# A mixture-of-experts stage whose first product swaps its stationary and its moving operand

## The chip, the cores and the metric

The kernel runs on one core of one Trainium2 chip. The metric is the device time of one execution in microseconds; the median of several runs is compared, and one execution was recorded by the hardware profiler.

## The reference, cut to what matters

The reference is one decoder layer over 8 x 256 = 2048 tokens of width 512, in float32: an attention block with quantised weights, a long-convolution block, and a feed-forward block, each followed by a layer norm. The change lies in the feed-forward block. A gate picks 2 of 8 experts for each token; the token's row is scaled by its score, cast to bfloat16, and sent through the expert. A shared expert in float32 sees every token.

```python
xb = routed.astype(jnp.bfloat16)                 # rows of the chosen tokens, scaled
for e in range(NUM_EXPERTS):
    h = jax.nn.silu(xb @ w1e.T) * (xb @ w3e.T)   # 512 -> 256, twice
    oe = (h @ w2e.T).astype(routed.dtype)        # 256 -> 512
    out_r = out_r + jnp.where((expert_ids == e)[:, None], oe, 0.0)
out = out.at[token_idx].add(out_r)               # beside the shared expert's rows
```

## The kernel before

The layer goes through its blocks one after the other. In the last one, the rows of the chosen tokens are scattered to DRAM, sorted by expert, in regions of 128 rows. A schedule is made on the chip: a table of 39 slots (`SLOTS`, two for each of 16 token tiles and 7 spare), each of which is one tile of 128 rows with one expert. Which expert a slot has is known only at run time, so TensorE reads it from the table `exptab` into a register (`loaded`, L425): 13 slots in each of two loads ahead of the stage, the others one by one inside the first product of the slot before, from slot 25 on.

One slot s takes these steps, each on the engine named:

- SP loads the slot's rows to `slot_x` (up to 8 slots ahead); TensorE transposes them in four pieces of 128 columns (`transpose_slots`, L2110) and VectorE copies them to `xsT` (L1618).
- TensorE makes the first product (`up`, L2119): for each of the four pieces c of the 512 inputs, the stationary is `xsT` and the moving operand is the expert's 512 columns of `w13` (256 of w1 and 256 of w3). Rows of tokens come out, in one bank of PSUM.
- ScalarE takes the silu of the first 256 columns (`slot_silu`, L1006); VectorE multiplies it by the other 256 (`hidden`, L1626) into `hrow`, 128 tokens x 256 in bfloat16.
- TensorE transposes `hrow` in two pieces (`transpose_hidden`, L2131) and ScalarE copies them to `hT` (`hT_copy`, L1019).
- TensorE makes the second product (`down`, L2140) with `hT` as the stationary and the expert's `w2` as the moving operand; ScalarE copies the rows out (`y_copy`, L1012) and POOL places them in DRAM (L732). VectorE computes the places meanwhile (`y_rows`).

The order of the work is written out by hand for each engine. TensorE's order for iteration s of 41 is: transposes of slot s + 1, first product of slot s, transposes of the hidden rows of slot s - 1, second product of slot s - 2. Each engine waits with semaphores for the steps of the others.

Of the kernel before, what the change touches and what calls it, by code (L numbers as in the profile page):

```python
# [8 lines left out]
BF16 = mybir.dt.bfloat16  # L9
U32 = mybir.dt.uint32  # L10
I32 = mybir.dt.int32
ACT = mybir.ActivationFunctionType
AX = mybir.AxisListType

P = 128
# [6 lines left out]
E_N, HID = 8, 256  # L22
# [3 lines left out]
C = D // P  # L26
# [10 lines left out]
SLOTS = TOP * TILES + E_N - 1  # L37
# [7 lines left out]
def ds(i, n):  # L45
    return bass.ds(i, n)
# [101 lines left out]
def decoder_layer(nc, x, skip, ctx_t, wqkv_t, wproj_t, kpad, gate_t, ebias, w13_t, w2_t, sw13_t, sw2_t, out):  # L148
    stack = ExitStack()
    with stack:  # L150
        base = -(-nc.sbuf_base // 128) * 128

        def at(name, kb, shape, dt):
            return nc.alloc_sbuf_tensor_at(name, shape, dt, offset=base + int(kb * KB))

        def sem(name):
            return stack.enter_context(nc.semaphore(name))
# [34 lines left out]
        identb = at("identb", 200.5, [P, P], BF16)  # L192
# [28 lines left out]
        w13 = at("w13", 128, [P, E_N, C, 2 * HID], BF16)  # L221
# [44 lines left out]
        xsT = at("xsT", 105, [P, 2, C, P], BF16)  # L266
        silu = at("silu", 107, [P, 3, HID], F32)
        hT = at("hT", 110, [P, 3, 2, P], BF16)
# [1 line left out]
        yg = at("yg", 96, [P, 8, TOP, D], BF16)  # L270
        dest = at("dest", 200.75, [P, GROUPS * GT * TOP], F32)
        spare_row = at("spare_row", 200.875, [P, SLOTS], F32)
        hrow = at("hrow", 117, [P, 3, HID], BF16)
        spare, y_row = at("spare", 86.5625, [P, 8], F32), at("y_row", 86.59375, [P, 8], U32)
        y2 = at("y2", 0, [P, 4, D], F32)
        orow = at("orow", 120, [P, 4, D], F32)
# [12 lines left out]
        def bank(i):  # L289
            return ps[:, i, :]  # L290

        def bank_bf(i):
            return ps[:, i, :].bitcast(BF16)
# [39 lines left out]
            "rows_ready", "dest_ready", "xs_zeroed", "schedule_ready", "y_row_ready"))  # L333
        scattered = [sem("scattered%d" % a) for a in range(RING // TOP)]
        rows_in = [sem("rows_in%d" % a) for a in range(8)]
        xsT_ready, xsT_copied, up_ready, silu_ready, h_ready, hT_ready, hT_copied, down_ready, y_ready = (sem(n) for n in (
            "xsT_ready", "xsT_copied", "up_ready", "silu_ready", "h_ready", "hT_ready", "hT_copied", "down_ready", "y_ready"))
        ys_placed = [sem("ys_placed%d" % a) for a in range(4)]
        sum_ready, y2_ready, yvar_ready, yrstd_ready, ynmr_ready, out_ready = (sem(n) for n in (
            "sum_ready", "y2_ready", "yvar_ready", "yrstd_ready", "ynmr_ready", "out_ready"))  # L340
# [19 lines left out]
        def early_bank(pos):  # L360
            return bank((0, 1, 2, LOGITS)[pos % 4])
# [7 lines left out]

        def up_bank(s):  # L370
            return bank(2 + s % 2)

        def hT_bank(s):
            return bank_bf(4 + s % 2 * 3)[:, 0:HID]

        def down_bank(s):
            return bank(5 + s % 2)
# [43 lines left out]
        CHUNK = 13  # L421

        def loaded(engine, table, first, n, most):

            return list(nc.values_load_multi_w_load_instructions(  # L425
                table[0:1, first:first + n], engines=[engine], min_val=0, max_val=most,
                skip_runtime_bounds_check_because="both tables are sums of counts made on the chip, within bounds")[1])
# [323 lines left out]
        def _(act):  # L751
# [249 lines left out]
            def slot_silu(s):  # L1001
                act.wait_ge(up_ready, s + 1)
                if s >= 3:

                    act.wait_ge(h_ready, s - 2)
                nc.scalar.activation(silu[:, s % 3, :], up_bank(s)[:, 0:HID], ACT.Silu).then_inc(silu_ready, 1)  # L1006

            def y_copy(s):
                act.wait_ge(down_ready, s + 1)
                if s >= 4:  # L1010
                    act.wait_ge(ys_placed[s % 4], 16 * (s // 4))
                nc.scalar.activation(slot_y[:, s % 4, :], down_bank(s), ACT.Copy).then_inc(y_ready, 1)  # L1012

            def hT_copy(s):
                act.wait_ge(hT_ready, s + 1)
                if s >= 3:

                    act.wait_ge(down_ready, s - 2)
                nc.scalar.activation(hT[:, s % 3, :, :].rearrange("p c n -> p (c n)"), hT_bank(s),  # L1019
                                     ACT.Copy).then_inc(hT_copied, 1)  # L1020

            for s in range(SLOTS + 2):
                if s < SLOTS:
                    slot_silu(s)
                if 1 <= s <= SLOTS:
                    hT_copy(s - 1)
                if s >= 2:
                    y_copy(s - 2)

# [12 lines left out]
        def _(dve):  # L1042
# [578 lines left out]
            def hidden(s):  # L1621
                dve.wait_ge(silu_ready, s + 1)
                if s >= 3:

                    dve.wait_ge(hT_ready, s - 2)
                nc.vector.tensor_tensor(hrow[:, s % 3, :], silu[:, s % 3, :],  # L1626
                                        up_bank(s)[:, HID:2 * HID], ALU.mult).then_inc(h_ready, 1)

            def y_rows(s):
# [11 lines left out]
            for s in range(SLOTS):  # L1641
                if s + 1 < SLOTS:
                    xsT_copy(s + 1)
                y_rows(s)
                hidden(s)
# [20 lines left out]
        def _(pe):  # L1666
# [422 lines left out]
            for pos in range(EARLY):  # L2089
                if pos >= 4:  # L2090
                    pe.wait_ge(early_added, pos - 3)
                for hc in range(2):
                    last = nc.tensor.matmul(early_bank(pos), hsT[:, hc, pos * P:(pos + 1) * P], sw2[:, hc, :],
                                            start=hc == 0, stop=hc == 1)
# [3 lines left out]
            experts = loaded(mybir.EngineType.PE, exptab, 0, CHUNK, E_N - 1)  # L2098
# [6 lines left out]
            def transpose_slots(s):  # L2105
                pe.wait_ge(rows_in[s % 8], 16 * (s // 8 + 1))
                if s >= 2:
                    pe.wait_ge(xsT_copied, s - 1)
                for c in range(C):
                    last = nc.tensor.transpose(xsT_bank(s)[:, c * P:(c + 1) * P], slot_x[:, s % 8, c * P:(c + 1) * P],  # L2110
                                               identb[:, :])
                last.then_inc(xsT_ready, 1)

            def up(s):
                pe.wait_ge(xsT_copied, s + 1)
                if s >= 2:
                    pe.wait_ge(h_ready, s - 1)
                for c in range(C):
                    last = nc.tensor.matmul(up_bank(s), xsT[:, s % 2, c, :], w13[:, ds(experts[s], 1), c, :].squeeze(1),  # L2119
                                            start=c == 0, stop=c == C - 1)  # L2120
                    if c == 2 and 2 * CHUNK <= s + 1 < SLOTS:

                        experts.extend(loaded(mybir.EngineType.PE, exptab, s + 1, 1, E_N - 1))
                last.then_inc(up_ready, 1)

            def transpose_hidden(s):
                pe.wait_ge(h_ready, s + 1)
                if s >= 2:
                    pe.wait_ge(hT_copied, s - 1)
                for hc in range(HID // P):  # L2130
                    last = nc.tensor.transpose(hT_bank(s)[:, hc * P:(hc + 1) * P], hrow[:, s % 3, hc * P:(hc + 1) * P],  # L2131
                                               identb[:, :])
                last.then_inc(hT_ready, 1)

            def down(s):
                pe.wait_ge(hT_copied, s + 1)
                if s >= 2:
                    pe.wait_ge(y_ready, s - 1)
                for hc in range(HID // P):
                    last = nc.tensor.matmul(down_bank(s), hT[:, s % 3, hc, :],  # L2140
                                            w2[:, ds(experts[s], 1), hc, :].squeeze(1), start=hc == 0,
                                            stop=hc == HID // P - 1)
                last.then_inc(down_ready, 1)

            transpose_slots(0)
            for s in range(SLOTS + 2):
                if s + 1 < SLOTS:
                    transpose_slots(s + 1)
                if s < SLOTS:
                    up(s)  # L2150
                if 1 <= s <= SLOTS:
                    transpose_hidden(s - 1)
                if s >= 2:
                    down(s - 2)

# [61 lines left out]
```

## Time and profile before

| what | value |
|---|---|
| median of 3 runs | 726.25 us (724.95 to 727.15) |
| the profiled execution's time | 725.0 us |
| its span, first to last instruction | 723.2 us |
| mean granted clock of TensorE | 0.943 of 2.4 GHz |
| stage of the slot tiles | about 611 to 677 us of the span |
| TensorE busy (matmul, weight load) | 86%, 62% of the span |
| VectorE, ScalarE, POOL busy | 77%, 55%, 52% |

Busy shares are of the whole span; the stage that the change touches is a tenth of it and is read by itself in the rows below. In those rows PE is TensorE's matmuls, PEld its weight loads, DVE is VectorE, ACT is ScalarE. A matmul's recorded duration holds the way through the array, so that matmuls in a stream overlap in the records: what they cost is the distance of their starts.

### The profile page before, as it was taken

To read this page: it belongs to the slowest core of one execution; us is meant where nothing else is said; L and a number is where in the kernel's file an instruction comes from. 1 tells how busy PE (TensorE), PEld (TensorE's weight loads), DVE (VectorE), ACT (ScalarE), POOL (GpSimd) and SP (SyncE) were. 2 spreads that over 40 slices of the span, in tenths; PEclk is the share of its full clock that TensorE was granted. 3 is DMA by queue.
4 is the path that set the end of the run, shared out by engine and by line. 5 is a ranking of instruction groups with operands and counts; after the bars stand their busy time and mean duration, and the time that the engine had idled before them with its cause. 6 is when DMAs were issued, how large, how long until landed. Compare 5 with 4: busy or idle time off the path is not lost.

```text
span 723.2 us, 13789 instructions
## 1 busy us (share of the span) xinstructions
PE 621.5 (86%) x4263; PEld 447.9 (62%) x4290; DVE 556.2 (77%) x1336; ACT 398.6 (55%) x1068; POOL 374.8 (52%) x300
## 2 busy tenths in 40 slices
PE   0766889889889669889799999999689999999890
PEld 0455666666666437667577777777568884555330
DVE  3667899899987778999988787877768545666375
ACT  4798899899999813112122221222447761677343
POOL 1000043143143169889699999998225554555433
PEclk9898999999999969999899999999899989999996
DMA  9989999999999232182223212312039313554483
GB/s 340 377 261 290 283 224 147 163 167 147 171 168 157 64 137 65 67 181 65 65 65 109 87 65 67 129 66 89 1 48 218 85 60 116 155 162 140 143 258 124
DMA packets 68893, 103.56 MB, mean 143 GB/s; under 512 B 3889, under 2 KB 40753, under 8 KB 68337
## 3 DMA queue, kind: packets, MB, share of 16 engines
q1 hardware_dynamic: 58240, 83.73, 46.2%
q0 software_dynamic: 10608, 19.29, 11.4%
q8 instruction: 22, 0.36, 0.2%
q14 instruction: 23, 0.18, 0.1%
HBM read 91.94 MB, written 50.45 MB: 197 GB/s over the span
## 4 chain that ended last, share of the span: by engine, by line
PE 61%; DVE 21%; ACT 9%; issue 5%; DMA 2%; POOL 1%; SPq 0%; DVEq 0%; POOLq 0%; ACTq 0%
PE ps L1911 23%; PE ps L1998 6%; PE ps L2119 5%; DVE probs L1169 4%; ACT probs L781 4%; PE ps L1913 3%; PE ps L1741 3%; PE ps L1750 3%; PE ps L1707 2%; PE ps L2140 2%; PE ps L1971 2%; DVE kvl L1374 2%; PE ps L2163 2%; PE ps L1792 2%; DVE prod L1382 1%
## 5 line engine op out<-in xcount | busy, mean ns | idle before, releaser
L1911 PE MATMUL ps<-kvh,toep 128*128 128x512 f32 x576 | 155.0, 424 | 7.7 <-DVE prod L1382 6.3
L897 ACT ACTIVATE kvh<-kv 128x1024 fp32r<-128x1024 f32 x64 | 54.2, 847 | 173.5 <-POOL kv L602 172.2
L1911 PEld LDWEIGHTS ps<-kvh,toep 128*128 128x128 f32 x576 | 112.2, 195 | 47.1 <-issue 21.0
L602 POOL TENSOR_TENSOR kv<-x1T,ctxT 128x1024 f32 (+1 forms) x63 | 129.6, 2078 | 16.6 <-PE ps L1913 10.1
L781 ACT ACTIVATE probs<-probs,small 128x128 f32<-128x128 f32 (+1 forms) x256 | 112.4, 446 | 1.6 <-DVE small L1169 1.6
L1382 DVE TENSOR_TENSOR prod<-ps,ctxT 128x2048 f32<-128x2048 f32 x32 | 73.2, 2288 | 26.1 <-PE ps L1913 25.5
L1169 DVE CUSTOM_DVE_ANT_0 probs<-ps,maskb 128x128 f32<-128x128 f32 (+1 forms) x256 | 73.3, 352 | 13.6 <-PE ps L1741 13.0
L1392 DVE TENSOR_REDUCE red<-prod 128x256 f32<-128x2048 f32 x32 | 73.2, 2286 | 2.3
L544 POOL TENSOR_TENSOR small<-small 128x2 f32<-128x2 f32 x7 | 5.0, 712 | 134.6 <-DVE small L1221 134.6
L1911 PE MATMUL ps<-kvl,toep 128*128 128x512 f32 x288 | 71.1, 390 | 2.4 <-DVE kvl L1374 2.4
L1750 PE MATMUL ps<-ident,probs 128*128 128x128 f32 x384 | 56.4, 287 | 10.6 <-ACT probsT L790 7.7
L1911 PEld LDWEIGHTS ps<-kvl,toep 128*128 128x128 f32 x288 | 53.8, 188 | 14.2 <-DVE kvl L1374 3.1
L611 POOL TENSOR_TENSOR kvl<-kv,kvh 128x512 fp32r<-128x512 f32 x32 | 57.8, 1807 | 4.4 <-ACT kvh L897 2.7
L790 ACT ACTIVATE probsT<-ps 128x384 f32<-128x384 f32 x128 | 53.9, 492 | 11.3 <-PE ps L1750 10.0
L732 POOL DMA_INDIRECT y_dram<-slot_y,y_row x39 | 37.6, 964 | 35.2 <-DVE y_row L1637 33.4
L1374 DVE TENSOR_TENSOR kvl<-kv,kvh 128x1024 fp32r<-128x1024 f32 x32 | 53.9, 1685 | 2.4 <-ACT kvh L897 2.4
L1750 PEld LDWEIGHTS ps<-ident,probs 128*128 128x128 f32 x384 | 42.2, 144 | 21.2 <-issue 14.7
L781 ACT ACTIVATION_READ_ACCUMULATOR probs<-probs,small 128x1 f32 x256 | 49.2, 192 | 0.0
L698 POOL DMA_INDIRECT slot_dram<-xrow_a,slots x26 | 28.2, 1084 | 27.3 <-ACT xrow_a L958 12.7
L2119 PE MATMUL ps<-w,xsT 128*128 x149 | 39.0, 379 | 0.8 <-DVE xsT L1618 0.4
L1707 PE MATMUL ps<-xqT,wqkv 128*128 128x256 bf16 x256 | 36.9, 293 | 0.4 <-ACT wqkv L764 0.3
L565 POOL TENSOR_TENSOR convT<-ctxT,small 128x1024 f32 (+1 forms) x7 | 14.8, 2113 | 39.2 <-DVE small L1238 39.2
(211 smaller groups left out, 1225.1 us busy)
## 6 DMA issues: line engine op xcount, KB each, us to landing
slot_dram<-kpad SPq DMA_DIRECT2D x1, 17476.0 KB, 148.7
toep_dram<-k_dram SPq DMA_DIRECT2D x1, 16384.0 KB, 70.4
toep<-toep_dram SPq DMA_DIRECT2D x16, 1024.0 KB, 5.3
w<-w_t POOLq DMA_DIRECT2D x3, 2048.0 KB, 16.6
slot_x<-slot_dram SPq DMA_DIRECT2D x39, 128.5 KB, 2.1
ctxT<-ctx_t SPq DMA_DIRECT2D x1, 4096.0 KB, 29.9
yg<-y_dram SPq DMA_DIRECT2D x16, 256.0 KB, 3.7
out<-orow SPq DMA_DIRECT2D x16, 256.0 KB, 2.0
```

What stands on the lines that cost most here:

```text
L602: nc.gpsimd.tensor_tensor(kv[:, s, mc:mc + 2, :].rearrange("p c (b j i) -> p (c b) j i", b=B, i=FI), over_i(filter_cols(x1T, h)[:, rows, : ...
L611: nc.gpsimd.tensor_tensor(kvl[:, s, mc, :], kv[:, s, mc, :], kvh[:, s, mc, :].bitcast(F32), ALU.subtract).then_inc(kvl_pool, 1)
L781: last = nc.scalar.activation(probs[:, q % 2, k, lo:hi], probs[:, q % 2, k, lo:hi], ACT.Exp, scale=-1.0, bias=negmax[:, o:o + 1], accum_ou ...
L790: nc.scalar.activation(probsT[:, h % G, :], bank(WORK[side])[:, 0:3 * P], ACT.Copy).then_inc(w_free[side], 1)
L897: nc.scalar.activation(kvh[:, s, mc, :], kv[:, s, mc, :], ACT.Copy).then_inc(kvh_ready, 1)
L1169: nc.vector.tensor_tensor_reduce(probs[:, q % 2, k, lo:hi], ps[:, k, lo:hi], maskb[:, 1 - t:2, :].rearrange("p x n -> p (x n)"), -1.0, NO_ ...
L1374: nc.vector.tensor_tensor(kvl[:, s, 0:2, :], kv[:, s, 0:2, :], kvh[:, s, 0:2, :].bitcast(F32), ALU.subtract).then_inc(kvl_dve, 1)
L1382: nc.vector.tensor_tensor(prod[:, :].rearrange("p (n j i) -> p n j i", n=CB, i=FI), ps[:, s * C:(s + 1) * C, :].rearrange("p c (b j i) -> ...
L1392: nc.vector.reduce_sum(red[:, s, :, :], prod[:, :].rearrange("p (n j i) -> p n j i", n=CB, i=FI), axis=AX.X).then_inc(red_ready, 1)
L1750: last = nc.tensor.transpose(bank(WORK[side])[:, k * P:(k + 1) * P], probs[:, h // G % 2, h % G, k * P:(k + 1) * P], ident[:, :])
L1911: nc.tensor.matmul(bank(s * C + lc), toep[:, q, k, part, block_], moving[:, s, mc, :], start=mc == 0 and part == 0 and not low, stop=low a ...
L2119: last = nc.tensor.matmul(up_bank(s), xsT[:, s % 2, c, :], w13[:, ds(experts[s], 1), c, :].squeeze(1), start=c == 0, stop=c == C - 1)
```

## The change

The first product of a slot swaps its operands. The stationary is now a block of 128 x 128 of the expert's `w13`, and the moving operand is `xsT`, 128 columns of tokens. The 512 columns of w1 and w3 make four blocks n, the 512 inputs four pieces c, so there are sixteen matmuls of 128 columns in place of four of 512. What comes out is transposed: partitions are hidden columns, and the four blocks lie side by side in the bank. The silu and the product with the second half work on that in the same shape, and VectorE writes `hT` directly. The transposes of the hidden rows, their PSUM bank, ScalarE's copy, the tile `hrow` and two semaphores go. VectorE's product now waits for the second product of three slots before, and the second product waits for VectorE's product.

```diff
-                    dve.wait_ge(hT_ready, s - 2)
-                nc.vector.tensor_tensor(hrow[:, s % 3, :], silu[:, s % 3, :],
+                    dve.wait_ge(down_ready, s - 2)
+                nc.vector.tensor_tensor(hT[:, s % 3, :, :].rearrange("p c n -> p (c n)"), silu[:, s % 3, :],
                                         up_bank(s)[:, HID:2 * HID], ALU.mult).then_inc(h_ready, 1)
...
-                for c in range(C):
-                    last = nc.tensor.matmul(up_bank(s), xsT[:, s % 2, c, :], w13[:, ds(experts[s], 1), c, :].squeeze(1),
-                                            start=c == 0, stop=c == C - 1)
-                    if c == 2 and 2 * CHUNK <= s + 1 < SLOTS:
+                for n in range(2 * HID // P):
+                    cols = slice(n * P, (n + 1) * P)
+                    for c in range(C):
+                        last = nc.tensor.matmul(up_bank(s)[:, cols], w13[:, ds(experts[s], 1), c, cols].squeeze(1),
+                                                xsT[:, s % 2, c, :], start=c == 0, stop=c == C - 1)
+                    if n == 2 and 2 * CHUNK <= s + 1 < SLOTS:
 
                         experts.extend(loaded(mybir.EngineType.PE, exptab, s + 1, 1, E_N - 1))
                 last.then_inc(up_ready, 1)
 
-            def transpose_hidden(s):
+            def down(s):
                 pe.wait_ge(h_ready, s + 1)
-                if s >= 2:
-                    pe.wait_ge(hT_copied, s - 1)
-                for hc in range(HID // P):
-                    last = nc.tensor.transpose(hT_bank(s)[:, hc * P:(hc + 1) * P], hrow[:, s % 3, hc * P:(hc + 1) * P],
-                                               identb[:, :])
-                last.then_inc(hT_ready, 1)
-
-            def down(s):
-                pe.wait_ge(hT_copied, s + 1)
                 if s >= 2:
                     pe.wait_ge(y_ready, s - 1)
...
-                if 1 <= s <= SLOTS:
-                    transpose_hidden(s - 1)
                 if s >= 2:
                     down(s - 2)
```

In ScalarE's loop the function `hT_copy` and its call go in the same way.

## Rows read from the trace of the kernel before

**Rows 1.** Windows, the slot tiles: us, busy by engine, PEclk, DMA share, GB/s.
```profile
core 0: us, PE busy (x) PEld busy (x) DVE busy (x) ACT busy (x) POOL busy (x), PEclk, DMA share, GB/s
611.00:677.00 66.00, 64.40 (x461) 36.49 (x471) 41.31 (x157) 44.98 (x117) 35.57 (x37) 1.00 0.48 148
```

**Rows 2.** Chain of waits, 630 to 637 us: start, length, what.
```profile
630.39 0.11 PE ps L2131 x2
630.50 0.43 PE ps L2140 x2
630.93 0.22 PE ps L2110 x4
631.16 0.86 PE ps L2119 x4
632.02 0.11 PE ps L2131 x2
```

**Rows 3.** Groups by line, 611.2 to 676.6 us: busy us, mean ns, idle before.
```profile
L1012 ACT ACTIVATE slot_y<-ps 128x512 bf16<-128x512 f32 x39 | 23.6, 604 | 0.2
...
L1626 DVE TENSOR_TENSOR hrow<-silu,ps 128x256 bf16<-128x256 f32 x39 | 16.4, 421 | 20.7 <-ACT silu L1006 20.7
...
L1006 ACT ACTIVATE silu<-ps 128x256 f32<-128x256 f32 x39 | 15.0, 383 | 30.7 <-PE ps L2119 30.7
L1019 ACT ACTIVATE hT<-ps 128x256 bf16<-128x256 bf16 x39 | 14.8, 378 | 0.1
```

**Rows 4.** Single lines, L2119 and L2140: ns min/median/max, first and last start.
```profile
L2119 PEldq FUSED_REGOPS  x156: 46/46/51, 612.2 to 673.1; - x156
L2119 PEld LDWEIGHTS ps<-w,xsT x156: 95/98/98, 612.3 to 673.6; 128*128 128x128 bf16 x156
...
L2140 PEldq FUSED_REGOPS  x78: 46/46/46, 615.3 to 676.0; - x78
```

**Rows 5.** Timeline, weight loads with TensorE's array empty: start, length together, count.
```profile
612.30 0.35 PEld L2119 LDWEIGHTS ps<-w,xsT 128*128 128x128 bf16 x3 [0.39 <-issue]
...
614.68 0.22 PEld L2119 LDWEIGHTS ps<-w,xsT 128*128 128x128 bf16 x2
...
675.95 0.22 PEld L2140 LDWEIGHTS ps<-w,hT 128*128 128x128 bf16 x2 [0.39 <-issue]
```

**Rows 6.** Timeline, transposes: loads on an empty array, matmuls in the stream.
```profile
611.28 0.24 PEld L2110 LDWEIGHTS ps<-identb,slot_x 128*128 128x128 bf16 x4 [1.78 <-issue]
...
632.40 0.39 PE L2110 MATMUL ps<-identb,slot_x 128*128 128x128 bf16 x4
```

**Rows 7.** Single lines, 675 to 675.25 us: a wait and the register step behind it.
```profile
L2138 PEldq EVENT_SEMAPHORE  x1: 51/51/51, 675.1 to 675.1; - x1
...
L2140 PEldq FUSED_REGOPS  x1: 46/46/46, 675.2 to 675.2; - x1
```

**Rows 8.** Single lines, loads of expert numbers, and one with its next step.
```profile
L425 PEldq TENSOR_LOAD <-exptab x13: 298/302/456, 652.0 to 671.7; - x13
...
L425 PEldq TENSOR_LOAD <-exptab x1: 309/309/309, 655.2 to 655.2; - x1
...
L2119 PEldq FUSED_REGOPS  x1: 46/46/46, 655.6 to 655.6; - x1
```

**Rows 9.** Chain of waits, end of the stage.
```profile
673.32 0.88 PE ps L2119 x4
...
674.22 0.39 ACT silu L1006
...
674.63 0.43 DVE hrow L1626
...
675.11 0.29 PE ps L2131 x2
...
675.95 0.62 PE ps L2140 x2
```

**Rows 10.** Windows, two stretches of the attention block (columns as in rows 1).
```profile
40.00:55.00 15.00, 10.55 (x143) 8.02 (x143) 7.83 (x41) 14.40 (x50) 0.00 (x0) 1.00 0.95 275
55.00:70.00 15.00, 9.30 (x88) 6.73 (x87) 11.29 (x46) 11.73 (x36) 0.00 (x0) 0.80 0.95 287
```

More of the change, by code:

```diff
@@ L272, in decoder_layer @@
         spare_row = at("spare_row", 200.875, [P, SLOTS], F32)
-        hrow = at("hrow", 117, [P, 3, HID], BF16)
         spare, y_row = at("spare", 86.5625, [P, 8], F32), at("y_row", 86.59375, [P, 8], U32)
@@ L335, in decoder_layer @@
         rows_in = [sem("rows_in%d" % a) for a in range(8)]
-        xsT_ready, xsT_copied, up_ready, silu_ready, h_ready, hT_ready, hT_copied, down_ready, y_ready = (sem(n) for n in (
-            "xsT_ready", "xsT_copied", "up_ready", "silu_ready", "h_ready", "hT_ready", "hT_copied", "down_ready", "y_ready"))
+        xsT_ready, xsT_copied, up_ready, silu_ready, h_ready, down_ready, y_ready = (sem(n) for n in (
+            "xsT_ready", "xsT_copied", "up_ready", "silu_ready", "h_ready", "down_ready", "y_ready"))
         ys_placed = [sem("ys_placed%d" % a) for a in range(4)]
@@ L371, in up_bank @@
             return bank(2 + s % 2)
-        def hT_bank(s):
-            return bank_bf(4 + s % 2 * 3)[:, 0:HID]
         def down_bank(s):
@@ L1012, in y_copy @@
                 nc.scalar.activation(slot_y[:, s % 4, :], down_bank(s), ACT.Copy).then_inc(y_ready, 1)
[L1014 to L1020, printed above, removed]
             for s in range(SLOTS + 2):
@@ L1024, in _ @@
                     slot_silu(s)
-                if 1 <= s <= SLOTS:
-                    hT_copy(s - 1)
                 if s >= 2:
@@ L2150, in _ @@
                     up(s)
-                if 1 <= s <= SLOTS:
-                    transpose_hidden(s - 1)
                 if s >= 2:
```

## The prediction, made before the change was run

> **What bounds the kernel now.** I looked first at the windows view for the stretch in which the slot tiles run, 611 to 677 us of the span [rows 1]. TensorE is busy 64.40 of 66.00 us there at a granted clock of 1.00, and no other engine passes 45. The chain of waits for a few tiles inside it [rows 2] holds TensorE alone: one slot takes 0.22 us for the four transposes of its rows (L2110), 0.86 us for the first product (L2119), 0.11 us for the two transposes of the hidden rows (L2131), 0.43 us for the second product (L2140). That is 1.62 us by the rows; the same piece comes back after 1.63 us (630.39 to 632.02). So today a slot costs what its columns cost the array: 4 x 0.215 + 2 x 0.215 + 6 x 0.055. The groups by line [rows 3] show the others waiting: ScalarE's silu idles 30.7 us for L2119, VectorE's product 20.7 us for that silu. ScalarE needs 0.605 + 0.383 + 0.378 = 1.37 us a slot. Nothing beside TensorE can be the bound unless TensorE gets faster by more than 0.2 us a slot.
>
> There is a second clock in TensorE that the busy share doesn't show: its sequencer. The view of line 2119 [rows 4] has a record FUSED_REGOPS for each of the 156 matmuls with an expert's register in its address (39 slots x 4), and L2140 has 78 (39 x 2). Each such address is computed by a register step that stands in TensorE's own instruction stream ahead of its matmul, with a record of 46 ns.
>
> **What a register step costs in fact.** Its record is short, but what counts is how soon the next one can follow. That is seen only where the array is empty and each weight load starts as soon as it is issued. There are three such places [rows 5]: three loads of the first slot in 0.35 us, two loads of the third slot in 0.22 us, two loads of the last slot's second product in 0.22 us. With 0.098 us for a load [rows 4] the starts lie (0.35 - 0.098) / 2 = 0.126 and 0.22 - 0.098 = 0.122 us apart. I take 0.124. The transposes, whose addresses are constants, show that the load itself isn't the reason: four loads in 0.24 us on an empty array are (0.24 - 0.098) / 3 = 0.047 us apart [rows 6]. In a stream, four 128-column matmuls in 0.39 us of 0.219 each are 0.057 apart [rows 6], so there each load is hidden behind the matmul ahead of it. The Trainium skill, Perfetto Trace Analysis, section on the sequencer-only instruction, says that a record of this kind holds the execution alone and leaves out decoding and the push of semaphores. The rows agree (0.046 recorded, 0.124 apart); by the record alone eighteen steps would be 0.83 us and the sum below would have no loss in it.
>
> A wait that stands as an instruction (EVENT_SEMAPHORE, 51 ns by its record) costs like a step: the one at 675.1 us is followed by the register step at 675.2 [rows 7], so 0.10; with the rounding of these rows, and 0.124 as its upper end, I take 0.11. The load of an expert number that stands inside the first product from slot 25 to 37 (13 times) has a record of 0.302 us, and from 655.2 to the next register step at 655.6 are 0.4 us [rows 8]; I take 0.30 + 0.06, the 0.06 being what the wait above adds to its record: 0.36, between 0.30 and 0.45.
>
> Today the sequencer needs a slot 6 x 0.124 + 4 x 0.11 = 1.18 us, with an expert load 1.54. That is under 1.63, so all of it is hidden behind the array.
>
> **The change, part by part.** (1) The first product goes from 4 matmuls of 512 columns to 16 of 128. The moving operand's address becomes constant and the stationary's takes the register: still one address with the expert in it per matmul, sixteen different ones, so sixteen register steps. No weight load of the trace has a register in its address; from below I bound the step by the shortest distance of two sequencer items, 0.105 (the 0.10 above), from above by the step and a whole load one after the other, 0.046 + 0.098 = 0.144; I take 0.124, since the rows that it is nearest to also have one step, one load and one matmul each. On the array the sixteen cost 16 x 0.056 = 0.90 us in place of 0.86. (2) The two transposes of the hidden rows go, 0.11 us of array time, and with them the wait at L2129. (3) ScalarE's copy of 0.378 us goes; ScalarE had slack, so nothing but the end of the stage gets it. (4) VectorE's product writes hT directly, in the same shape: nothing. Its wait is now for the second product of the tile three before, which TensorE issues ahead of the first product whose end this instruction waits for anyway; behind it on VectorE stands only the copy of the next-but-one slot's rows. It can't bind. (5) The second product waits for VectorE's product rather than for ScalarE's copy. In TensorE's order it comes one whole first product after the one whose rows it needs; silu and product take 0.38 + 0.42 us, less than that. (6) Loads of slot rows and POOL's placing (0.96 us a slot) gain slack.
>
> **The sum.** The array would need 0.22 + 0.90 + 0.43 = 1.55 us a slot. The sequencer needs 18 x 0.124 + 3 x 0.11 = 2.56 us. The sequencer wins, the array starves between the pieces, and what was hidden now sets the pace. From the first weight load of the first product (612.3) to the last (673.6) today are 61.3 us [rows 4]. Up to that last load the sequencer then goes through 624 + 72 register steps (all first products, second products of 36 slots): 86.3 us; 108 waits: 11.9 us; 13 expert loads: 4.7 us. Together 102.9, so +41.6 us. After the last load the last matmul is shorter: today load to silu is 673.6 to 674.22, then 0.10 + 0.22, so -0.3. At the end of the stage [rows 9] the last second product starts at 675.95 behind VectorE's product, transposes and copy; without the two it starts about 0.05 + 0.10 after VectorE's end at 675.06, so 675.2: -0.75. Net +40.5 us. What follows (placing, the rows' way back, the normalisation) is one chain from there and moves as a whole. The profiled execution took 725.0 us (span 723.2 and 1.8 around it), which gives 765.5; it lies 1.25 under the median of the three runs, so for a median I forecast 726.25 + 40.5 = 766.8.
>
> **Rivals.**
> *The step is hidden and the array stays the bound* (faster). If sixteen addresses that differ by constants need less than 1.55 / 21 = 0.074 us per item, the sequencer keeps ahead and a slot takes 1.55 in place of 1.63: 39 x -0.08 - 0.75 = -3.9, 722.4 us. For it: the record of 0.046. Against it: the 0.122 to 0.126 wherever the array was empty [rows 5].
> *The weight loads become the bound.* With the step hidden, but twenty loads of 0.098 us a slot not: 20 x 0.098 + 0.43 = 2.39, +0.76 x 39 - 0.75 = +28.9, 755 us. Against it: 0.057 between loaded pairs [rows 6]. The Trainium skill, TensorE: Matmul & The Clock Gate, section on the back-to-back issue gap, gives about 81 ns for pairs of load and 128-column matmul in a real kernel; the trace has 57, and by 81 a slot would be 2.05 us and the time 742.
> *The clock falls.* The array would work 1.55 of 2.56 us. At 40 to 55 us TensorE was busy 10.55 of 15 at clock 1.00, at 55 to 70 us 9.30 of 15 at 0.80 [rows 10]. Wholly at 1.2 GHz the pairs and the second product take twice 1.55 = 3.1 us, then above the sequencer: 39 x (3.1 - 1.63) - 1 = +56, 782 us. Against it: a starved array that falls to 1.2 GHz is a full one again.
> *A register in the stationary needs a second step* (or an unfused pair): 39 x 16 x 0.10 = +62 more, 829 us. Against it: each address with a register in rows 4 needs one.
>
> **How the numbers follow.** Sequencer-bound as summed 0.76, array-bound 0.06, loads 0.03, clock 0.08, second step 0.07. The likeliest has a range of its own from 696 x (0.105 - 0.124) = -13 to 696 x (0.144 - 0.124) = +14: 753 to 781. Widened to 786 it takes in the clock and holds a little over 8 in 10; the array-bound case and the second step stay outside. A difference under 0.3% (2.2 us) can't be told from none: the array-bound case with a smaller gain, 0.01. Faster 0.05, slower 0.94.
>
> **What would show it.** In the profile after: 624 register steps at the first product's line, a slot period near 2.56 us (2.9 with an expert load), weight loads of that line 0.12 us apart with idle time of TensorE put down to "issue"; the last second product straight behind VectorE's product; no other engine waiting less than today. Wrong would be: a pace of 1.5 to 1.6 (array), a granted clock under 1.00 in the stage, more than 16 steps a slot at that line, or loads over 0.14 apart.

## The result, and the profile after

The changed kernel takes 773.2 us (median of 4 runs, 768.6 to 779.64) against 726.7 us: 1.065 times as long, 95% interval 1.057 to 1.073. Run again beside the experiments it took 773.15 us, 1.063 times (1.059 to 1.067). The forecast was 766.8 us, slower. In the changed kernel L2096 are the transposes of a slot's rows, L2107 is the first product (L2119 before) and L2119 the second (L2140 before).

The windows view of the same stage comes first. It now lasts 111 us where it was 66, and TensorE is still busy for 105.24 of them, at a granted clock of 1.00 as in [rows 1].

```profile
core 0: us, PE busy (x) PEld busy (x) DVE busy (x) ACT busy (x) POOL busy (x), PEclk, DMA share, GB/s
621.00:732.00 111.00, 105.24 (x857) 74.88 (x854) 43.41 (x156) 37.35 (x77) 34.70 (x36) 1.00 0.28 88
```

A busy share of 95% (98% before), and yet the array starves: each 128-column matmul has a record of 0.227 us, and they start 0.124 us apart where [rows 6] have 0.057, so the records overlap while the array itself waits. The view of line 2107 shows the 624 register steps, four times as many as in [rows 4], still with a record of 46 ns. The timeline of weight loads inside one slot gives their price.

```profile
L2107 PEldq FUSED_REGOPS  x624: 46/46/51, 621.7 to 730.2; - x156
L2107 PEld LDWEIGHTS ps<-xsT,w x624: 95/96/98, 621.8 to 730.3; 128*128 x156
L2107 PE MATMUL ps<-xsT,w x624: 219/227/228, 621.8 to 730.3; 128*128 128x128 bf16 x156
...
  issue: 10.1, 31
```

```profile
640.11 0.84 PEld L2107 LDWEIGHTS ps<-xsT,w 128*128 x7
```

Seven loads in 0.84 us are (0.84 - 0.096) / 6 = 0.124 us apart, where [rows 6] have 0.047 on an empty array with constant addresses. The chain of waits shows the slot that answers to [rows 2]: the first product takes 1.76 to 1.87 us in place of 0.86, the transposes of the hidden rows are gone, and the slot comes back after 2.75 and 2.70 us in place of 1.63.

```profile
641.87 0.60 PE ps L2119 x2
642.47 0.22 PE ps L2096 x4
642.70 1.76 PE ps L2107 x16
644.46 0.16 issue
644.62 0.60 PE ps L2119 x2
645.22 0.22 PE ps L2096 x4
645.44 1.87 PE ps L2107 x16
647.32 0.00 issue
647.32 0.60 PE ps L2119 x2
```

From the first weight load of the product to the last are 108.5 us, against 61.3. In the waits of the stage (us in total, times, longest) every other engine waits more than before: silu for the first product 75.5 us (30.7 in [rows 3]), VectorE's product for silu 64.2 (20.7), POOL for VectorE's row numbers 77.3 (33.4 before). Of the first, 13.9 us lie ahead of the first slot (12.3 before).

```profile
POOL y_dram L728 <- DVE y_row L1623: 77.3, 35, 13.7
ACT silu L1002 <- PE ps L2107: 75.5, 39, 13.9
DVE hT L1612 <- ACT silu L1002: 64.2, 39, 2.0
```

The profiled execution took 779.64 us and its stage began 9.5 us later than before. That is spread of the part ahead of the stage and not the change: in the second profile of the same kernel (773.83 us) the first product's first load is at 614.3 (612.3 before) and its last at 722.7, 108.4 us apart again.

```profile
L2107 PEld LDWEIGHTS ps<-xsT,w x624: 95/96/152, 614.3 to 722.7; 128*128 x156
```

### The profile page after: what moved, and what is told of

It is laid out like the page before. It is cut to its first block, busy times and chain, and to the rows that moved or that the text cites. A ratio compares the mean times of both kernels' runs of the same rounds, so it can differ in the third digit from the quotient of the medians.

```text
span 777.9 us, 14952 instructions
## 1 busy us (share of the span) xinstructions
PE 669.4 (86%) x4680; PEld 490.4 (63%) x4680; DVE 559.7 (72%) x1336; ACT 392.3 (50%) x1029; POOL 373.5 (48%) x300
## 4 chain that ended last, share of the span: by engine, by line
PE 59%; DVE 21%; ACT 7%; issue 7%; DMA 2%; POOL 2%; SPq 0%; DVEq 0%; POOLq 0%; ACTq 0%
PE ps L1897 21%; PE ps L2107 9%; DVE probs L1155 4%; PE ps L1984 4%; ACT probs L777 3%; PE ps L1736 3%; PE ps L1727 3%; PE ps L1899 3%; PE ps L2119 3%; PE ps L1693 2%; PE ps L1957 2%; PE ps L1778 2%; DVE kvl L1360 2%; PE ps L2140 1%; DVE prod L1368 1%
## 5 line engine op out<-in xcount | busy, mean ns | idle before, releaser
L1897 PE MATMUL ps<-kvh,toep 128*128 128x512 f32 x576 | 152.4, 419 | 7.7 <-DVE prod L1368 6.3
L1897 PEld LDWEIGHTS ps<-kvh,toep 128*128 128x128 f32 x576 | 110.2, 192 | 46.5 <-issue 21.0
L2107 PE MATMUL ps<-xsT,w 128*128 128x128 bf16 x624 | 79.9, 226 | 3.9 <-issue 3.7
L728 POOL DMA_INDIRECT y_dram<-slot_y,y_row x39 | 37.6, 964 | 81.5 <-DVE y_row L1623 77.3
L2107 PEld LDWEIGHTS ps<-xsT,w 128*128 x624 | 57.6, 96 | 23.2 <-issue 6.3
L1736 PE MATMUL ps<-ident,probs 128*128 128x128 f32 x384 | 58.5, 295 | 9.6 <-ACT probsT L786 6.7
L1612 DVE TENSOR_TENSOR hT<-silu,ps 128x256 bf16<-128x256 f32 x39 | 16.4, 421 | 64.2 <-ACT silu L1002 64.2
L1736 PEld LDWEIGHTS ps<-ident,probs 128*128 128x128 f32 x384 | 44.3, 149 | 20.2 <-issue 13.8
L1002 ACT ACTIVATE silu<-ps 128x256 f32<-128x256 f32 x39 | 15.0, 384 | 75.5 <-PE ps L2107 75.5
```

The lines of the kernel that those rows point to most:

```text
L1736: last = nc.tensor.transpose(bank(WORK[side])[:, k * P:(k + 1) * P], probs[:, h // G % 2, h % G, k * P:(k + 1) * P], ident[:, :])
L1897: nc.tensor.matmul(bank(s * C + lc), toep[:, q, k, part, block_], moving[:, s, mc, :], start=mc == 0 and part == 0 and not low, stop=low a ...
L2107: last = nc.tensor.matmul(up_bank(s)[:, cols], w13[:, ds(experts[s], 1), c, cols].squeeze(1), xsT[:, s % 2, c, :], start=c == 0, stop=c == ...
```

## The experiments

The theory: the register steps in TensorE's instruction stream set the pace. Rivals: short matmuls with a load each are slow by themselves; a register in the stationary's address delays the load; the array is the bound; the new waits cost.

Code is cut where `...` stands; of a long line the operand alone is shown.

**No register in the first product** (fixed16). All sixteen blocks are those of expert 0, so the choice of the expert is left out.

```diff
...
-w13[:, ds(experts[s], 1), c, cols].squeeze(1)
+w13[:, 0, c, cols]
...
```

> The changed kernel with the sixteen blocks of the first product always taken from expert 0, so that no address in it needs a register; the choice of the expert is left out of the first product. Theory (register steps set the pace): the sequencer then needs 2 x 0.124 + 3 x 0.11 = 0.58 us a slot, the array 1.55 is the bound again, first to last weight load of the first product about 59 us in place of 108.5, time about 723 (a little faster than before). Rival (sixteen short loads and matmuls are slow by themselves) and rival (the second product waiting straight for VectorE stalls TensorE): nothing changes, about 770.

Measured: 724.75 us, ratio 0.999 (0.996 to 1.002); 58.6 us from first to last load. The chain of waits has the array as the bound, sixteen matmuls with their loads in 0.89 us, a slot in 1.55.

```profile
640.93 0.22 PE ps L2096 x4
641.15 0.89 PE ps L2107 x16
642.05 0.43 PE ps L2119 x2
642.48 0.22 PE ps L2096 x4
```

So neither the sixteen pieces nor the new waits cost anything. All of the loss goes with the register steps. 0.89 / 16 is 0.056 us for a pair of load and matmul. The 81 ns that the Trainium skill gives for such a pair (TensorE: Matmul & The Clock Gate, the section on the back-to-back issue gap) don't hold for this stream; the measurement decides.

**The kernel before with sixteen register steps** (split_before). Operands not swapped.

```diff
-                for c in range(C):
-                    last = nc.tensor.matmul(up_bank(s), xsT[:, s % 2, c, :], w13[:, ds(experts[s], 1), c, :].squeeze(1),
-                                            start=c == 0, stop=c == C - 1)
+                for n in range(2 * HID // P):
+                    cols = slice(n * P, (n + 1) * P)
+                    for c in range(C):
+                        last = nc.tensor.matmul(up_bank(s)[:, cols], xsT[:, s % 2, c, :],
+                                                w13[:, ds(experts[s], 1), c, cols].squeeze(1),
+                                                start=c == 0, stop=c == C - 1)
...
```

> The kernel before, operands not swapped, with the first product cut into sixteen matmuls of 128 columns, each with the expert's register in its moving address; transposes and copy stay. Theory: 18 register steps and 4 waits a slot, 18 x 0.124 + 4 x 0.11 = 2.67 us, with the same extra as in the changed kernel about 2.8; about 112 us from first to last weight load, about 776 us. Rival (the register in the stationary, or the swap, is what costs): the array needs 0.22 + 0.90 + 0.11 + 0.43 = 1.66 us a slot, time about 728.

Measured: 777.76 us, ratio 1.071 (1.065 to 1.076); 112.9 us from first to last load. The loss is there without the swap, whichever operand has the register. The 4.4 us that the stage takes beyond the changed kernel's 108.5 fit one more wait a slot (35 x 0.11 = 3.9).

```profile
L2121 PEldq FUSED_REGOPS  x624: 46/46/51, 614.2 to 727.1; - x156
L2121 PEld LDWEIGHTS ps<-w,xsT x624: 95/96/98, 614.3 to 727.2; 128*128 128x128 bf16 x156
```

**Twelve and eight of sixteen** (dose12, dose8). Blocks with n from 3, or from 2, are those of expert 0.

```diff
...
-w13[:, ds(experts[s], 1), c, cols].squeeze(1)
+w13[:, ds(experts[s], 1) if n < 3 else slice(0, 1), c, cols].squeeze(1)
...
```

> The changed kernel with the register in twelve of the sixteen addresses; the fourth block column is always that of expert 0, so a quarter of the choice is left out. Theory: 14 x 0.124 + 3 x 0.11 = 2.07 us a slot and about 0.1 of extra, still the sequencer: 39 x 2.17 + 4.7 = 89 us from first to last load, about 753 us. Rival (each register in a stationary costs its share): three quarters of the loss, about 761.

> The changed kernel with the register in eight of the sixteen addresses; half the choice is left out. Theory: 10 x 0.124 + 3 x 0.11 = 1.57 us a slot, level with the array's 1.55; with the extra and the 13 expert loads 39 x 1.65 + 4.7 = 69 us from first to last load, about 732 us. Rival (each costs its share): half the loss, about 750.

Measured: 753.27 us (ratio 1.036, 1.032 to 1.041) and 738.23 us (1.016, 1.010 to 1.023); 88.6 and 70.5 us from first to last load. With 108.5 for sixteen and 58.6 for none (fixed16), the first four steps taken away are worth 19.9 us of the stage, the next four 18.1, the last eight only 11.9; four steps of 0.124 us in 39 slots are 19.3. That bend is where the sequencer meets the array; a cost of each register by itself would be a straight line, with 96 us at twelve and 84 at eight. The time with eight is 6 us over the 732 expected, though its stage came within 1.5 us: the profiled execution began the stage 3.0 us later than the kernel before (615.3 against 612.3), and 0.8 us more lie behind its last load.

```profile
L2107 PEldq FUSED_REGOPS  x468: 46/46/51, 615.6 to 704.0; - x156
...
L2107 PEldq FUSED_REGOPS  x312: 46/46/51, 615.2 to 685.3; - x156
```

(The first of these rows is of twelve, the second of eight.)

**More work for the array** (more_array). Eight further transposes a slot into an unused bank.

```diff
+                for extra in range(2 * C):
+                    nc.tensor.transpose(bank_bf(4)[:, extra * P:(extra + 1) * P],
+                                        slot_x[:, s % 8, extra % C * P:(extra % C + 1) * P], identb[:, :])
```

> The changed kernel with eight more transposes a slot, of the same rows into an unused bank: 8 x 0.056 = 0.45 us of array time, no register step more. Theory (the sequencer sets the pace, the array starves): eight pairs of load and matmul with constant addresses took about 0.02 us between two waits, so about 0.04 us a slot, 2.76; at most 2 us in all against the changed kernel beside it. Rival (the array is the bound at the slower pace, or a lower clock is): 39 x 0.45 = +17 us.

Measured: 776.42 us, against 773.15 for the changed kernel beside it; 110.0 us from first to last load against 108.4. The stage grew by 1.6 us while the array got 17 us more to do. The array was not the bound. The medians differ by 3.3 us where at most 2 were expected; in the two profiles 1.3 us of the difference lie ahead of the stage (615.6 against 614.3).

```profile
642.41 0.22 PE ps L2099 x4
642.63 1.56 PE ps L2110 x16
...
L2110 PEld LDWEIGHTS ps<-xsT,w x624: 95/96/98, 615.6 to 725.6; 128*128 x156
```

**The changed kernel again** (after_again).

> The changed kernel once more, beside the next three. Theory: the stage repeats at 2.72 us a slot and 108.5 us from first to last weight load, since it is paced by steps of a fixed length. The first profile had the stage 9.5 us later than before, and nothing of the change lies ahead of it: if that was the spread of one execution, the stage starts here within 5 us of before and the time is about 772; if the change moves what is ahead of it, it starts 9 us later again and the time is about 780.

Measured: as told with the result; the stage repeated within 0.1 us and began at 614.3.

```diff
...
+                parts = [(n, c, w13[:, ds(experts[s], 1), c, n * P:(n + 1) * P].squeeze(1))
+                         for n in range(2 * HID // P) for c in range(C)]
+                for k, (n, c, block) in enumerate(parts):
+                    if k % 2 == 0:
+                        for later in parts[k:k + 2]:
+                            nc.lower_val(later[2].offset * 2 + FIRST_WEIGHT, engines=[mybir.EngineType.PE])
                     last = nc.tensor.matmul(up_bank(s)[:, n * P:(n + 1) * P], block,
...
```

> The changed kernel, whole, with the addresses of two blocks computed together ahead of their two matmuls, so that one register step makes two addresses: 8 steps for the first product in place of 16. Theory (what counts is the number of steps and their length): a step with twice the arithmetic has a record between 46 and 92 ns, so 8 x (0.124 to 0.170) + 2 x 0.124 + 3 x 0.11 = 1.57 to 1.94 us, with 0.14 of extra as in the changed kernel 1.71 to 2.08; 71 to 86 us from first to last load, 735 to 750 us. Rival (each weight load with a register in it costs, however its address is made): no change, about 772.

Measured: 742.47 us, ratio 1.021 (1.017 to 1.026); 78.7 us from first to last load. A step now has a record of 74 ns, and the timeline has six pairs of loads in 0.88 us, (0.88 - 0.115) / 5 = 0.153 us from pair to pair (0.115: one pair's own length). All 624 loads have a register still, so that isn't the cost.

```profile
L2110 PEldq FUSED_REGOPS  x312: 74/74/88, 613.4 to 692.0; - x156
...
639.97 0.88 PEld L2111 LDWEIGHTS ps<-xsT,w 128*128 x12
```

**Four addresses to a step** (shared_steps). The weights lie in four tensors, one for each piece c, so that the four addresses of a block column have all but one addition in common.

```diff
-        w13 = at("w13", 128, [P, E_N, C, 2 * HID], BF16)
+        w13 = [at("w13_%d" % c, 128 + 8 * c, [P, E_N, 2 * HID], BF16) for c in range(C)]
...
+                    blocks = [w13[c][:, ds(experts[s], 1), cols].squeeze(1) for c in range(C)]
+                    for c, block in enumerate(blocks):
+                        nc.lower_val(block.offset * 2 + (147584 + 8 * KB * c + 2 * (P - 1)), engines=[mybir.EngineType.PE])
+                    for c, block in enumerate(blocks):
+                        last = nc.tensor.matmul(up_bank(s)[:, cols], block, xsT[:, s % 2, c, :],
...
```

> The changed kernel, whole, with the weights of the first product kept in four tensors, one for each piece of the inputs, so that the four addresses of a block column share their arithmetic and one register step makes all four: 4 steps in place of 16. The loads of these weights are cut in four instead of two, two early and two late. Theory: 4 x 0.17 + 2 x 0.124 + 3 x 0.11 = 1.26 us a slot, under the array's 1.55: 58.6 us from first to last load as with constant addresses, about 723 to 725 us, level with or a little under the kernel before. Rival (a register in the stationary delays its load even where the sequencer has time): over 1.6 us a slot, 727 or more.

Measured: 721.87 us (12 runs), ratio 0.994 (0.991 to 0.997) to the kernel before: 0.6% under it. From first to last load 59.6 us, 1.7 less than before and 1.0 more than with constant addresses; where the rest of the gain comes from was not followed. The chain of waits has the sixteen matmuls in 0.89 us, as with constant addresses.

```profile
L2113 PEldq FUSED_REGOPS  x156: 74/74/88, 614.0 to 673.3; - x156
...
641.57 0.89 PE ps L2115 x16
642.46 0.43 PE ps L2127 x2
642.89 0.22 PE ps L2101 x4
```

## Why the prediction held, and where its sum was off

The main mechanism was right: sixteen register steps a slot, 0.124 us apart, a sequencer that becomes the bound and an array that starves. The runs rule out the rivals: the step isn't hidden (108.5 us, not 60), the loads aren't the bound (fixed16), there is one step to an address (624), and the clock didn't set the pace. It stayed at 1.00 in the first profile. In the second it was at 0.50 (1.2 GHz) from 615.7 to 619.1 us, 1.7 us after a stretch, 612 to 614 us, in which TensorE's matmuls were busy for 0.66 of 2.00 us. Seven loads of the first product take the same 0.84 us there, and the stage takes the same 108.4 us (windows with the columns as above, then the timeline).

```profile
612.00:614.00 2.00, 0.66 (x5) 0.24 (x4) 1.01 (x2) 0.00 (x0) 0.00 (x0) 1.00 0.92 232
...
616.00:618.00 2.00, 2.00 (x19) 1.73 (x18) 1.04 (x4) 0.38 (x1) 0.00 (x0) 0.50 0.18 58
```

```profile
616.57 0.84 PEld L2107 LDWEIGHTS ps<-xsT,w 128*128 x7
```

The Trainium skill (Perfetto Trace Analysis, the section on the sequencer-only instruction) has decoding and the push of semaphores outside the record of a step. The traces agree that the record is not the cost, at two lengths: 46 ns recorded and 124 apart, 74 and 153.

The size came out 6 us short, 40.5 forecast against 46.5 in the medians, and two terms of the sum account for it.

The first is the pace: 102.9 us forecast, 108.5 and 108.4 measured. Steps, waits and expert loads cost what was put down for them; what wasn't put down is that every so often the next instruction comes late. By the starts of the single records, 572 of the 624 steps have another of them as the sequencer's next item. In the first profile 57 of these were followed 0.13 to 0.28 us later rather than 0.124, in the second 57 too. One place in the program is common to both lists, so the delays are not tied to an instruction. With those at waits and expert loads they come about every 1.1 us and make 0.14 us a slot, 39 x 0.14 = 5.5 us. They go with time and not with the number of instructions: in the profiles of twelve steps (dose12) and of more_array 31 and 32 of TensorE's instructions lie on average between two delays of 0.01 us or more, where the changed kernel has 26 or 27, and the delays are as far apart in time. The medians lie above the sum by as much. What causes the delays was not tried and stays open.

The second is the end of the stage: -0.75 and -0.3 forecast. VectorE's last product does end sooner, but the last second product doesn't start behind it. Its loads start at 731.96, behind ScalarE's copy of an earlier slot's rows, when VectorE has been done since 731.36; and what ends last is POOL, which places the last three slots one behind the other, 1.27 us apart, in both kernels (the timelines of POOL, before and then after). The middle one before is put down to ScalarE, but the 0.30 us ahead of it are what POOL leaves between two placings anyway.

```profile
676.12 0.96 POOL L732 DMA_INDIRECT y_dram<-slot_y,y_row  x1 [0.44 <-issue]
677.39 0.97 POOL L732 DMA_INDIRECT y_dram<-slot_y,y_row  x1 [0.30 <-ACT slot_y L1012]
678.66 0.97 POOL L732 DMA_INDIRECT y_dram<-slot_y,y_row  x1 [0.30 <-issue]
```

```profile
732.48 0.96 POOL L728 DMA_INDIRECT y_dram<-slot_y,y_row  x1 [1.53 <-ACT slot_y L1008]
733.75 0.96 POOL L728 DMA_INDIRECT y_dram<-slot_y,y_row  x1 [0.30 <-issue]
735.02 0.97 POOL L728 DMA_INDIRECT y_dram<-slot_y,y_row  x1 [0.30 <-issue]
```

From the last weight load to the last placing are 678.66 - 673.6 = 5.1 us before and 735.02 - 730.3 = 4.7 after: -0.3, about what the shorter last matmul was forecast to give, and nothing of the -0.75. The forecast followed the last slot and took POOL to have slack, when its queue of three slots was what ended the stage. With both terms put right the sum is 40.5 + 5.6 + 0.7 = 46.8.

## What to carry to other kernels

Where matmuls take their address from a register, count the register steps of a stage by the distance of their starts, not by their records, and set that sum beside the array's columns; smaller matmuls multiply the steps while the columns stay the same. Read the distance where the array is empty, since a busy array hides it, and don't trust a busy share made of records that overlap. Where the steps are the bound, lay out the weights so that several addresses share their arithmetic and ask for them together: sixteen steps a slot cost 46 us here, and four left the stage within 1 us of none.

## What the runs showed of the hardware that was not expected

A register step costs its record and about 0.078 us: 0.046 gives 0.124 apart, 0.074 gives 0.153. Twice the arithmetic in one step is therefore much less than two steps (0.153 against 0.248). At 1.2 GHz the steps kept their 0.124 us: (0.84 - 0.105) / 6 = 0.122 between the loads shown, with 0.105 for a load there. The instruction stream of TensorE, when it was the bound, lost some 0.14 us in 2.7 to delays that moved from one execution to the next.
